# Routing three images together before the last stage of an eight-core vision tower: the dense image moved to the end, rows kept sorted in DRAM, plain loads in place of gathers

### What does this kernel compute?

```python
h = edges(x)                                    # (32, 256, 256): images of 256 tokens, 256 channels
h = h + attention(layernorm(h)); h = h + ffn(layernorm(h))
h = h + delta_rule_attention(layernorm(h))      # 16 heads of 16, ends in o @ Wo
h = h + moe(layernorm(h))

def moe(x2):                                    # 8 experts, each token goes to the best 2
    probs = softmax(x2 @ router_w)
    top_p, top_e = top_k(probs, 2)
    y_e   = gelu(x2 @ w_in[e] + b_in[e]) @ w_out[e] + b_out[e]
    return sum over the two chosen e of top_p * y_e      # 256 -> 256 -> 256
```

### What was edited?

- The dense image is image 3 (`DENSE = NB - 1`); images 0 to 2 are the routed ones.
- `LAST` gets `P1 a1 P2 a2 l1 X1 x1 l2 X2 x2`. So all three routed images are projected, layernormed and turned in the delta block; SyncE loads their h2 there. Only image 3 is left to project in the back block.
- The three are ranked together: `chosen()` works on 6 tiles of tokens at once in place of `ranks(n)` on 2, three times; `count()` and `where()` too.
- A row gets two more columns (ROW = 258 numbers, 1,032 bytes): the place that its first result shall have, and the expert of its first choice plus one. The 12 scatters write the rows to `scr_rows_of_slots` in the order of the slots ("sorted"), so that slot i is rows 128 i to 128 i + 127. SyncE loads the slots in five plain DMAs, of 2, 3, 4, 5 and 5 slots. The 19 gathers are gone.
- `y_rows(g)` makes the destination of every row's result from the two columns; GpSimd's `scatter_y(i)` scatters each slot's result to `scr_rows_of_tokens`, a slot at a time, as it comes. The 19 stores, and the 12 gathers at the end, are gone; SyncE loads each image's results in one plain DMA.
- The exponentials of the routed images are one instruction on GpSimd behind the scatters; those of the dense image are on ScalarE (`Exp`).
- TensorE's register load of slot i + 1 stands behind `up_slot(i)` in place of ahead of it.
- The rows cleared beforehand are 2,432 in place of 12,288.

```diff
-CLEARED = 16
+CLEARED = 4
+MARK = 2
+ROW = C + MARK
...
-        LAST = "O24 O20 O21 O22 O23 e2 P0 a0 K2 O34 O30 O31 O32 O33 n2 q2 e3 l0 K3 R2 X0 r2 x0 n3 q3 R3 r3"
+        LAST = ("O24 O20 O21 O22 O23 e2 P0 a0 K2 O34 O30 O31 O32 O33 P1 n2 q2 e3 l0 a1 K3 R2 X0 r2 x0 P2 n3 q3 a2 l1 "
+                "R3 r3 X1 x1 l2 X2 x2")
...
             signals.clear(sp)
+            sp.wait_ge(s_op, 1)
+            for n in range(1, NB):
+                sp.dma_start(lead.h2[n], image(h_dram, n)).then_inc(lead.s_h2[n], 16)
...
             lead.weigh(pool)
-            lead.rnorm(pool, 0)
+            for n in range(NB - 1):
+                lead.rnorm(pool, n)
...
         @block.sync
         def _(sp):
-            for n in range(1, NB):
-                sp.dma_start(h2[n], image(h_dram, n)).then_inc(lead.s_h2[n], 16)
-            for i in range(SLOTS):
-                sp.wait_ge(s_syo, i + 1)
-                sp.dma_start(rows_y[i * P:(i + 1) * P, :], ys[i][:, :]).then_inc(s_sys, 16)
+            sp.wait_ge(sg.s_scat, 16 * TOP * J)
+            for g, (i, many) in enumerate(zip(STARTS, GROUPS)):
+                sp.dma_start(xg[:, i:i + many, :], rows_x[i * P:(i + many) * P, :].rearrange("(s p) c -> p s c", p=P)
+                             ).then_inc(sg.s_xg[g], 16)
+            sp.wait_ge(sg.s_sys, 16 * SLOTS)
+            for n in range(DENSE):
+                first_row = SPARE + n * T * TOP
+                sp.dma_start(yg[n], rows_y[first_row:first_row + T * TOP, :].rearrange(
+                    "(a p k) c -> p a k c", a=NT, k=TOP)).then_inc(sg.s_yg[n], 16)
...
+            def exponentials():
+                pool.wait_ge(sg.s_lsub, 1)
+                pool.wait_ge(sg.s_base, 5)
+                g_.tensor_tensor(pexp[:, :, :], euler[:, :, :], lsub[:, :, :], ALU.pow).then_inc(sg.s_pexp, 1)
+
+            def scatter_y(i):
+                pool.wait_ge(sg.s_syo, i + 1)
+                pool.wait_ge(sg.s_yid, group_of(i) + 1)
+                g_.indirect_dma_start(
+                    out=rows_y[:, :], out_offset=bass.IndirectOffsetOnAxis(y_of[:, i:i + 1], 0),
+                    in_=ys[i][:, :], in_offset=None).then_inc(sg.s_sys, 16)
...
+            numbers_after()
+            pool.wait_ge(sg.s_rows, 1)
+            pool.wait_ge(loads.s_blank, loads.blank_done)
+            for n in range(DENSE):
+                scatter(n)
+            exponentials()
             for i in range(SLOTS):
-                gather(i)
-                if i == 3:
-                    exponentials(3)
+                scatter_y(i)
...
+            def ranks(p_of, many, to):
+
+                then(CP(lg[:, 0:many, :], p_of), sg.s_rank)
+                mine_ = lg[:, 0:many, :].unsqueeze(3).to_broadcast([P, many, E, E])
+                theirs = lg[:, 0:many, :].unsqueeze(2).to_broadcast([P, many, E, E])
+                some = lambda a: a[:, 0:many, :, :]
+                TT(some(gt), theirs, mine_, ALU.is_gt)
+                then(TT(some(eq), theirs, mine_, ALU.is_equal), sg.s_rank)
+                then(TT(some(eq), some(eq), first[:, :, :].unsqueeze(1).to_broadcast([P, many, E, E]), ALU.mult),
+                     sg.s_rank)
+                then(TT(some(gt), some(gt), some(eq), ALU.add), sg.s_rank)
+                then(RED(to, some(gt), AX.X, ALU.add), sg.s_rank)
...
+            def y_rows(g):
+
+                some = slice(STARTS[g], STARTS[g] + GROUPS[g])
+                dve.wait_ge(sg.s_xg[g], 16)
+                mark = lambda c: xg[:, some, C + c:C + c + 1].rearrange("p s o -> p (s o)")
+                then(STT(is_first[:, some], mark(1), 1.0, ids_f[:, some], ALU.subtract, ALU.is_equal), sg.s_slot)
+                then(TT(y_row[:, some], is_first[:, some], mark(0), ALU.add), sg.s_slot)
+                TT(y_of[:, some], y_row[:, some], slot[:, some, 0], ALU.max).then_inc(sg.s_yid, 1)
...
+            lead.residual(dve, DENSE, pA)
+            chosen()
+            lead.normed(dve, DENSE)
+            first_choice()
+            where()
+            less_max_dense()
+            less_max()
+            gates_dense()
             slots()
-            add(3)
-            biases()
-            add(4)
+            for e in range(EARLY):
+                add(e)
             x_out(0)
             x_out(1)
             for i in range(SLOTS):
                 if i + 2 < SLOTS:
                     x_out(i + 2)
                 h_out(i)
-                if i == 1:
-                    y_rows()
-                if 2 <= i < 1 + NB:
-                    gates(i - 1)
-                if 9 <= i < 9 + NB:
-                    add_bias(i - 9)
+                if i < len(GROUPS):
+                    y_rows(i)
+                if i == 5:
+                    gates()
+                if 11 <= i < 11 + NB:
+                    add_bias(i - 11)
...
+            lead.turned(sc, DENSE, pX)
+            sc.wait_ge(sg.s_lsub_d, 1)
+            A(pexp_d[:, :, :], lsub_d[:, :, :], ACT.Exp).then_inc(sg.s_pexp_d, 1)
+            for e in range(EARLY):
                 hidden(e)
...
+            lead.project(pe, DENSE, pA)
+            for n in range(DENSE):
+                logits(n)
+            count()
+            lead.turn(pe, DENSE, pX)
+            logits(DENSE)
             up(0)
+            for e in range(EARLY):
+                if e + 1 < EARLY:
+                    up(e + 1)
+                down(e)
+            pe.wait_ge(sg.s_ids, 1)
+            expert = {0: load_expert(0)}
...
                 if i < SLOTS:
-                    expert[i] = pe.value_load(ids[0:1, i:i + 1], min_val=0, max_val=E - 1)
                     up_slot(i, expert[i])
+                if i + 1 < SLOTS:
+                    expert[i + 1] = load_expert(i + 1)
```

More of the change, by code:

```diff
@@ L110, in tower @@
                       ctx.enter_context(nc.semaphore("expert_rows_cleared")))
-        signals = delta_rule(nc, NB, shared, banks, path, lead, wide, wo_h2, loads, ctx)
+        signals = delta_rule(nc, NB, shared, banks, path, lead, wide, wo_h2, loads, h_dram, ctx)
         middle.close()
-        back(nc, NB, shared, tiles, lead, loads, signals, h_dram, out)
+        back(nc, NB, shared, tiles, lead, loads, signals, out)
 class Loads:
@@ L1451, in _, with delta_rule @@
             rounds(pe, body)
[L1454 removed]
+def delta_rule(nc, NB, shared, banks, path, lead, wide, wo_h2, loads, h_dram, outer):
     f32 = mybir.dt.float32
@@ L2102, in delta_rule, with back @@
     return signals
-def back(nc, NB, shared, tiles, lead, loads, sg, h_dram, out):
+def back(nc, NB, shared, tiles, lead, loads, sg, out):
     f32, i32, u32 = mybir.dt.float32, mybir.dt.int32, mybir.dt.uint32
@@ L2110, in back @@
     EARLY = 5
-    J = (NB - 1) * NT
-    ROWS = J * P
+    DENSE = NB - 1
+    J = DENSE * NT
     SLOTS = slots_of(NB)
+    SPARE = SLOTS + 1
+    GROUPS = (2, 3, 4, 5, 5)
+    STARTS = [sum(GROUPS[:g]) for g in range(len(GROUPS))]
+    assert sum(GROUPS) == SLOTS
+    group_of = lambda i: max(g for g, first in enumerate(STARTS) if first <= i)
     rows_x = loads.rows_x
-    rows_y = nc.dram_tensor("scr_rows_of_slots", (SLOTS * P, C), f32, kind="Internal").ap()
+    rows_y = nc.dram_tensor("scr_rows_of_tokens", (SPARE + TOP * J * P, C), f32, kind="Internal").ap()
     with ExitStack() as ctx:
@@ L2307, in rows @@
-            def rows(n):
-                dve.wait_ge(s_cum, n)
-                cum = pB[:, (n - 1) * NT * E:n * NT * E].rearrange("p (a e) -> p a e", a=NT)
-                then(TT(place[:, :, :], cum, region[:, :].unsqueeze(1).to_broadcast([P, NT, E]), ALU.add), s_row)
-                for k in range(TOP):
-                    last = STT(place_k[:, k, :, :], rank[:, n, :, :], float(k), place[:, :, :], ALU.is_equal, ALU.mult)
-                then(last, s_row)
-                then(RED(row_f[:, n, :, :], place_k[:, :, :, :], AX.X, ALU.add), s_row)
-                TS(row_of[:, n, :, :], row_f[:, n, :, :], -1.0, None, ALU.add).then_inc(s_rows, 1)
@@ new lines, in chosen, with first_choice @@
+            def chosen():
+                dve.wait_ge(sg.s_lg, DENSE)
+                ranks(p_lg, J, rank[:, 0:J, :])
+                TS(sel[:, :, :], rank[:, 0:J, :], float(TOP), None, ALU.is_lt).then_inc(sg.s_sel, 1)
+            def first_choice():
+                dve.wait_ge(sg.s_base, 3)
+                then(STT(choice[:, :, :], rank[:, 0:J, :], 0.0, number[:, :, :], ALU.is_equal, ALU.mult), sg.s_rank)
+                RED(rows[:, :, :, C + 1:C + 2].rearrange("p n a o -> p n (a o)"),
+                    choice[:, :, :].rearrange("p (n a) e -> p n a e", n=DENSE), AX.X, ALU.add)
@@ L2327, in slots @@
+            def slots():
                 TT(end[:, :], begin[:, :], tiles_of[:, :], ALU.add)
-                then(STT(base_e[:, :], begin[:, :], -float(P), region[:, :], ALU.mult, ALU.add), s_slot)
                 each = lambda a: a[:, :].unsqueeze(1).to_broadcast([P, SLOTS, E])
-                TT(ge_b[:, :, :], slot[:, :, :], each(begin), ALU.is_ge)
```

(7 more changed lines are left out.)

587 lines of the change are left out of this document (242 added, 345 removed).

### Where does the old version spend its time?

One profiled execution on the slowest core, in us unless ns is written; L12 is line 12 of the kernel. 1 busy time (PEld: TensorE's weight loads), 2 busy tenths in 40 slices (PEclk: granted clock), 3 DMA queues, 4 the chain that ended last, 5 costly groups with the idle time before them and its releaser, 6 DMA issues. The chain is left out here.

```text
span 630.5 us, 9128 instructions; the slowest of 8 cores (611.8 to 630.5 us)
## 1 busy us (share of the span) xinstructions
PE 499.6 (79%) x3508; PEld 359.3 (57%) x3508; DVE 356.0 (56%) x838; ACT 200.2 (32%) x355; POOL 214.5 (34%) x244
## 2 busy tenths in 40 slices
PE   9999978899988887779537687598896983749991
PEld 7775655656655565556422254476775872537771
DVE  6243677754985479478995768144534664223314
ACT  0026216223512431434754876110112210113340
POOL 0200000325127112224679899200001378710024
PEclk9997999999997889979578889599968895669997
DMA  6501001000000000000345595425301012311124
GB/s 160 148 14 38 1 1 52 2 17 2 2 1 18 0 2 17 1 18 35 82 84 120 175 180 134 116 54 158 110 1 47 6 50 84 100 50 43 50 68 142
DMA packets 57483, 37.51 MB, mean 59 GB/s; under 512 B 39983, under 2 KB 54209, under 8 KB 57249
## 3 DMA queue, kind: packets, MB, share of 16 engines
q1 hardware_dynamic: 55156, 31.24, 19.4%
q0 software_dynamic: 2064, 5.64, 3.0%
q10 hardware_dynamic: 221, 0.06, 0.1%
HBM read 24.47 MB, written 16.65 MB: 65 GB/s over the span
## 5 line engine op out<-in xcount | busy, mean ns | idle before, releaser
L56 POOL TENSOR_TENSOR idle_pool<-idle_pool 1x1 f32<-1x1 f32 x14 | 4.8, 342 | 204.5 <-DVE ln_mv L877 202.9
L911 DVE TENSOR_TENSOR att<-p_ab,causal 128x768 f32<-128x768 f32 x32 | 30.5, 952 | 31.0 <-PE p_ab L1293 30.8
L1690 POOL TENSOR_TENSOR d_qk_causal<-d_qk_causal,causal 128x512 f32<-128x512 f32 x32 | 39.4, 1268 | 0.0
L2385 DVE COPY m_slot_xT<-m_pX 128x256 f32<-128x256 f32 x19 | 8.1, 425 | 52.6 <-PE m_pA L2587 31.1
L1293 PE MATMUL p_ab<-feats 64*128 64x256 f32 (+1 forms) x256 | 31.1, 364 | 7.1 <-DVE att L911 7.1
L1293 PEld LDWEIGHTS p_ab<-feats 64*128 64x128 f32 x256 | 23.1, 195 | 18.7 <-DVE att L911 9.4
L2472 ACT ACTIVATE m_slot_hT<-m_pB,m_bias 128x128 f32<-128x128 f32 x38 | 11.9, 363 | 63.2 <-PE m_pB L2595 52.6
L2224 POOL DMA_INDIRECT m_x_of_slot<-scr_rows_of_slots,m_y_row_of x12 | 11.4, 947 | 57.3 <-DMA scr_rows_of_slots<-m_y_of_slot 54.3
L1228 PE MATMUL p_c<-idle_pe 128*128 128x256 f32 x120 | 30.2, 393 | 0.0
L1133 ACT ACTIVATE fsq<-p_ab,sqscale 128x1024 f32<-128x1024 f32 x16 | 17.8, 1114 | 35.0 <-PE p_ab L1274 35.0
L1935 PE MATMUL p_d<-head_then_expert_weights,qkv_of_images 128*128 128x512 f32 x36 | 23.4, 737 | 5.5 <-ACT d_qk_causal L1835 5.3
(11 more groups left out here) (342 smaller groups left out, 1247.3 us busy)
## 6 DMA issues: line engine op xcount, KB each, us to landing
scr_rows_of_slots<-m_y_of_slot SPq DMA_DIRECT2D x19, 128.0 KB
scr_rows_of_experts<-d_inverse_wide SPq DMA_DIRECT2D x1, 2048.0 KB, 7.0
head_then_expert_weights<-in_w_in SPq DMA_DIRECT2D x1, 2048.0 KB, 11.2
head_then_expert_weights<-in_w_dn SPq DMA_DIRECT2D x1, 2048.0 KB, 17.6
xin<-in_x SPq DMA_DIRECT2D x12, 132.0 KB
xin<-in_x SPq DMA_DIRECT2D x24, 65.0 KB
scr_lanes_k<-d_kk_of_chunks SPq DMA_DIRECT2D x3, 512.0 KB, 2.7
scr_h<-h SPq DMA_DIRECT2D x4, 256.0 KB, 2.2
```

What stands on the lines that cost most here:

```text
L911: nc.vector.tensor_tensor(att[:, w % 2, :, :], psc[:, :, 0:T + P], causal[:, :].unsqueeze(1).to_broadcast([P, 2, T + P]), ALU.mult).then_i ...
L1690: TT(heads, heads, causal[:, 0:P].unsqueeze(1).to_broadcast([P, GH, P]), ALU.mult).then_inc(s_mq, 1)
```

### How fast was the old version?

| | |
|---|---|
| time, median of 3 runs | 631.83 us (631.08 to 634.78) |
| the profiled execution | 632.3 us; span of its slowest core (core 3) 630.5 us |
| spans of the eight cores | 611.8 to 630.5 us |
| busy, core 3 | PE 79%, DVE 56%, POOL 34%, ACT 32% of the span |
| back block, core 3 | from about 485 us to the end |

### What was expected?

Bounds: GpSimd's issuing before the slots and in the end's gathers, TensorE in the slots, plus core 3's 12.1 us remote wait. Savings of 8.3, 74.9 − 54 and 23.3 − 19.6 sum to 32.9: span 597.6, time 599, range 590 to 613.

### Did it help?

Change in run time: -4.3%.

The changed kernel takes 606.2 us (median of 4, 601.7 to 627.7) against 631.5 for the one before (630.1 to 634.8) in the same job: a ratio of 0.957, 95% interval 0.949 to 0.965. The ratios leave out executions in which one die ran at a visibly lower clock, as cores 2 and 3 did in the one of 627.7 (0.850 and 0.842). The profiled execution took 606.5, with a span of 604.7. I had forecast a span of 597.6. The range held the time; the 7 us between them are the subject of what follows.

A forecast was written before the change was run, and what follows sets the result against it.

The forecast's parts named there:

- The remote wait: Core 3's slots: VectorE's 12.1 us idle, released remotely, taken as gone with the gathers; rival that it stays, 0.22, 611.
- the rival with half a wait: Part of the rival that the remote wait stays (0.22): if only half of it stays, 605.
- my case: The main forecast for the whole kernel: 594 to 604 us, centred on 599, chance 0.5.
- The delta block: Block ahead of the back block, ending 3.6 us later for work behind q3; bounds +2 to +6.
- Up to the first slot: From the delta block's end to the first slot: 47.2 us to 35.4, first slot at 524, bounds 521 to 530.
- The two chains: Ahead of the first slot: scatter chain, rows loaded at 522, races dense-expert chain, done at 524; the later decides.
- 2.7 us later: Dense chain and time, if each ScalarE table switch cost the skill's 2.66 us; the forecast took the row's 1.28.
- The slots: Expert slots, 74.9 us to 54: remote wait gone (62.8), less 5 for clock, 4.8 for register load, plus 1.
- The end: Behind the slots to the last store: 23.3 us to 19.6, bound by VectorE, bounds 18 to 25.
- Serial links stay: Rival in the slots, 0.15: register load not hidden and clock down, 62.8 + 1 in place of 54; 608 to 609.
- Plain loads are no faster: Rival, 0.08: moving rows, not GpSimd's issue, set the gathers' pace; end 22.2 in place of 19.6, time 603.
- Slower: Rival in the slots, 0.05: each y scatter holds a slot about 2.9 us, up to 55 us in all, 654.

The follow-up runs named there:

- before_plain_x_loads: The kernel before, with its 19 gathers of x rows on GpSimd made plain loads of fixed rows on SyncE: 618.5 us, ratio 0.980.
- changed_again: The changed kernel as it is, run again on another chip for comparison: 608.4 us, ratio 0.962.
- late_register_load: The changed kernel with TensorE's register load put back ahead of `up_slot`: 611.4 us, ratio 0.967.
- combine_between: The changed kernel with VectorE's last work reordered, add(5), combine(0), add(6), combine(1), add(7), combine(2), and stores to match: 604.5 us, ratio 0.959.
- plain_x_stores: The changed kernel with GpSimd's 12 scatters of x rows made plain SyncE stores to fixed places: 604.8 us, 0.957; run again, 602.0 us, 0.953.
- before_early_register_load: The kernel before, with only TensorE's load of the next slot's register moved behind `up_slot`: 628.7 us, ratio 0.993.
- short_pause: combine_between with a pause of 1.2 us on GpSimd after the sixth of the twelve x scatters: 605.4 us, ratio 0.955.
- two_bursts: combine_between with a pause of 2.95 us on GpSimd after the sixth of the twelve x scatters: 602.7 us, ratio 0.954.

### Why was the prediction right or wrong?

**The remote wait: the step that failed.** "The gathers, beside which it stood, are gone; I take it as gone." The first half was right, and my argument against the rival too: the wait beside the slots came with the row of gathers and is gone without it (before_plain_x_loads). What I did not do is ask where else the changed kernel issues indirect DMAs in a row while TensorE passes work on. In the kernel before, the twelve scatters ran where TensorE had little to hand over (3.75 us busy of ten in their last stretch); the change puts the dense experts beside them. The wait moved and shrank from 12.1 to a cost of 6.3 us. That is the rival with half a wait, 605, to which I gave part of 0.22. So my case, 594 to 604, missed the time, and the range held it because this rival had widened it. Against my forecast, core 1's 7.1 us of span are these 6.3, 0.6 from a later start, 0.8 of other work ahead of the first slot and 0.1 in the slots, less 0.7 at the end.

**The delta block: +3.6, measured +3.9.** From q3's start to the last copy's end: 484.62 − 482.12 = 2.50 before, 488.77 − 482.33 = 6.44 after. I had X2 at 0.5; at the lower clock it took 1.12.

**Up to the first slot: 35.4, measured 35.5 on core 4, 36.1 on core 1 without scatters.** The two chains do end close together, as worked out: on core 4 the first slot follows the dense experts without a wait for its load, issued at 518.86, and in changed_again the same core waits 0.87 us for it. Inside the chains sizes were off. `count` took 3.2 us (498.85 to 502.00) and not 1.6, being at the lower clock as well. The table loads cost nothing: Exp's stood at 503.68 for 1.28 us, ahead of an exponential that waited for VectorE until 506.05, and Gelu's at 506.28, ahead of a hidden layer that waited for TensorE until 509.24. So what kept the time from being 2.7 us later is the cover. The Trainium skill ("ScalarE: Activation LUTs", section "What ACT_TABLE_LOAD costs") has 2.66 us for a switch, with its drain. The trace has less for Exp's on core 1:

```profile
503.07 0.60 ACT L431 ACTIVATE qk_causal_then_lead_in<-m_pX 128x512 f32<-128x512 f32 x1 [14.30 <-PE m_pX L448]
503.68 1.28 ACT L2464 ACT_TABLE_LOAD   x1
506.05 0.22 ACT L2464 ACTIVATE m_pexp_dense<-m_lsub_dense 128x16 f32<-128x16 f32 x1 [1.08 <-DVE m_lsub_dense L2311]
```

From the instruction ahead of the load to the one behind it are 506.05 − 503.67 = 2.38 us, and in them ScalarE also waited for VectorE.

**The slots: 54, measured 54.1, from two errors that cancel.** I charged 4.8 to the register load and 5 to the clock. The load alone is worth 6.0 to 7.0; of the 8.7 between 62.8 and 54.1 that leaves 1.7 to 2.7 for the clock and all else. That the sum came out is luck. For the load I took an idle 0.45 ahead of `up_slot`; this is the difference of two slots' lengths, and the idle time in the trace of before is 0.24:

```profile
589.26 1.13 PE L2587 MATMUL m_pA<-head_then_expert_weights,m_slot_xT 128*128 x4 [0.24 <-issue]
```

Nor is the visible idle time the whole cost: in late_register_load it is 3.2 us in ten slots on core 3, less than half of what the edit costs. Spread over all 19 slots the load is 0.32 to 0.37 each, so my 0.37 was about right and the 13 slots were too few. In which slots the rest lies was not looked for.

**The end: 19.6, measured 18.95.** VectorE is the bound as forecast; combine_between shows that its order was worth 1.5 more.

**The rivals.** *Serial links stay* fell: 54.1 us of slots. *Plain loads are no faster* fell: in combine_between the slots ended at 585.50, the y loads were issued at 589.32 and the first image's results were in use at 593.59, 8.1 us behind the slots, where the 12 gathers and what led to them had taken 607.19 to 625.82. The rule behind it in the Trainium skill ("DMA: Bandwidth & Descriptors", section "Issuing engines are not separate DMA queues"), that another issuer saves little, is not what this kernel showed: nineteen gathers issued elsewhere gave 13 us, most of it by letting signals through. For the twelve scatters the medians give 6.3 us on the chip where both kernels ran and nothing in the ratios of plain_x_stores. *Slower* fell: the y scatters come one per slot, 1.8 to 3.6 us apart, and no slot shows a remote release, as none came with 2.5 us between the x scatters.

**Open.** Why the row of 12 gathers at the end held signals in some profiles and none in before_plain_x_loads. Why cores 1 and 3 pay 6 us and cores 0 and 2 1 to 3. Why one die and not the other: it was die 0 in changed_again and late_register_load and die 1 in before_early_register_load and short_pause, four chips. What holds the signals was not seen, only when, and issuing was not told from landing. And no version here is surely better than the changed kernel: two_bursts has 602.7 us and 0.954 (0.950 to 0.959) against 606 to 608 and 0.957 and 0.962, with intervals that overlap.

### What carries over to other kernels?

When a wait with a "remote" releaser stands beside a row of GpSimd's indirect DMAs, look for every other such row, and for what TensorE hands on beside it in the new order. Break the row with other GpSimd work, or give fixed rows to plain loads, and measure it, since not every row holds signals. Compare the dies first, since the cost shows on one only, and find out again on each chip which one it is before one core is set against another. Where a register is loaded for the next matmul, load it one step early, and price it by moving it once with the clock of both runs beside it, not by the idle time in front of one instruction.

### What did the runs show of the hardware that was not expected?

- Twelve scatters in a row (0.96 us each, 0.27 to 0.30 apart) beside dense experts held TensorE's signals on one die for up to 10.10 us (core 3 of combine_between). Twelve with a pause of 2.95 us behind the sixth held none; with a pause of 1.2 us there, on another chip, the longest wait was 4.87. Each is one profile.
- A row of twelve gathers beside dense experts held signals on some cores (4.47 to 10.52 us), and on none in before_plain_x_loads.
- The wait was the same with never more than three scatters unlanded (9.79 us).
- Held signals to ScalarE and VectorE are let go together (522.09 and 522.19), 1.9 to 2.9 us behind the end of the last scatter on the four cores of die 0 in the changed kernel. Three of the four had one more release within the row: 6.7 us earlier on core 1 (515.48), 6.6 on core 3 (513.14), 4.4 on core 0 (514.69).
- The waits were worst on cores 1 and 3, whose scatters are 0.27 apart (42.5 us to the first slot), and mild on cores 0 and 2, whose scatters are 0.30 apart (37.3 to 39.1), in the changed kernel and in changed_again. That the gap is the reason was not tested.
- Which die is held up differs between chips.
- A register load ahead of its matmul cost 6.0 to 7.0 us in 19 slots with the clock much the same (before_early_register_load against before_plain_x_loads), 0.32 to 0.37 each, and 7.0 to 9.1 where the clock fell with it (late_register_load).
- A switch of ScalarE's table took at most 2.38 us from instruction to instruction.
